# Where the expert weights are asked for: ahead of the gate's tiles on SyncE, or in pieces beside them on ScalarE

## The chip, the cores and the metric

The kernel runs on one core of a Trainium2 chip. Its time is the device time of that core in microseconds (us); lower is better. The five engines are TensorE (PE in the rows, with PEld for its weight loads), VectorE (DVE), ScalarE (ACT), GpSimd (POOL) and SyncE (SP). SyncE, ScalarE and GpSimd can each start DMA transfers; rows that end in "q" (SPq, ACTq) are an engine's DMA-issuing or control instructions.

## What is computed

Two layers over a graph of 6250 nodes with 256 features and 106,250 edges. Each layer is a graph convolution followed by a mixture of 8 experts, each with a residual. Cut to the expert part, which the change touches:

```
x = x + graph_layer_0(layernorm(x))
# layer 0 experts: top 2 of 8 by a linear gate, each expert 256 -> 512 -> 256
scores = layernorm(x) @ Wg + bg;  idx = top_k(scores, 2)
x = x + sum over the 2 chosen experts of  gelu(xn @ W1[e] + b1[e]) @ W2[e] + b2[e]
x = x + graph_layer_1(layernorm(x))
# layer 1 experts: shared hidden layer 256 -> 1024, top 1 of 8
H = gelu(xn @ W1 + b1);  probs = softmax(H @ Wg + bg);  e = argmax(probs)
x = x + probs[e] * (H @ Wd[e] + bd[e])
```

## The kernel before

The program is a row of phases, each in a block of its own. All engines meet at a barrier between two phases. Each expert layer has two phases.

The first phase, `gate_dispatch` (L660), takes the 49 tiles of 128 rows through a software pipeline of `TILES + 4 + PIECES_OF` = 59 steps. SyncE loads tile t (128 KB), four tiles ahead at most (L742). VectorE normalises it in step t + 1 (L820). In step t + 2 TensorE transposes it (L910), VectorE copies the result out (L828) and ScalarE writes the row codes and, in layer 0, a second copy of the row (L872, L874). In layer 1 TensorE then computes the hidden layer in step t + 3 (L920) and ScalarE applies GELU to it in two halves of four instructions (L883). TensorE computes the gate's scores in step t + 4 (L933). After each group of 7 tiles VectorE picks the experts and the place of each row (`select`, L758 to L803), spread over the following steps. GpSimd waits for the places of a group and scatters its rows into `xs`, the rows sorted by expert, one indirect DMA for each tile and choice (L949): 98 in layer 0 and 49 in layer 1, and then 8 that write blank rows (L954).

Before all this ScalarE takes one square root over the 49 tiles' variances (L864), and VectorE turns that into the factor that every normalisation needs (L811). So nothing of the pipeline can begin before the square root.

The second phase, `experts` (L2138), loads the sorted rows and multiplies them by the experts' weights, which have to be in the on-chip memory by then.

The weights are brought in by a `Prefetch` (L960) that is handed to the gate as `beside`. It registers its two parts with the gate's block ahead of the gate's own code: on SyncE it starts every transfer (L973), and on ScalarE it waits until all of them have landed (L978, a wait that has no row of its own). An engine runs the parts registered for it one after the other. So SyncE asks for all weights before the first tile, and ScalarE waits for all weights before the square root. Layer 0 fetches `w1` (4.2 MB in two transfers and the small `b1_experts`), `deg` (1.95 MB, used by the second phase for node degrees), `w2` (4.2 MB) and `b2` (1.05 MB), together 11.4 MB. Layer 1 fetches `w2` (`Wd`, 8.4 MB) and `b2` (1.05 MB), together 9.4 MB.

Of the kernel before, what the change touches and what calls it, by code (L numbers as in the profile page):

```python
# [17 lines left out]
P = 128  # L18
D = 256
KD = D // P  # L20
# [47 lines left out]
EXPERTS = 8  # L68
TOP0, TOP1 = 2, 1
HID0, HID1 = 512, 1024  # L70
# [13 lines left out]
XS_ROWS = (NULL + 1) * P  # L84
HELD = 4 * GROUP
PIECES_OF = 6


def static(t):
# [567 lines left out]


@phase
def gate_dispatch(c, name, x_in, mv, eps, ident, consts, wg, bg_row, top, chunks, xs, rows_id, expert, starts, w1=None, b1=None, beside=None):  # L660

    nc = c.nc
    E = EXPERTS
# [5 lines left out]
    with ExitStack() as ctx:  # L669
# [45 lines left out]
        placed = c.sem(name + "_placed")  # L715
        tailed = c.sem(name + "_tailed")
        blanked = c.sem(name + "_blanked")
        nulled = c.sem(name + "_nulled")
        filled = c.sem(name + "_filled")
        passed = c.sem(name + "_passed")  # L720
        per = 16 * GROUP * top
        block = ctx.enter_context(nc.Block())
        if beside is not None:
            beside(block)

        def own_rows(t):
            return rows[:, t % HELD, 0, D:2 * D] if whole else x[:, t % SLOT]

        def steps(body):
            for t in range(TILES + 4 + PIECES_OF):  # L730
                body(At(t, t % SLOT, None, TILES), t)
# [17 lines left out]
        def _(dve):  # L749
# [64 lines left out]
            def body(at, s):  # L814
# [18 lines left out]
                g, piece = divmod(s - 4 - GROUP, GROUP)  # L833
                if s >= 4 + GROUP and g < GROUPS and piece < PIECES_OF and s < TILES + 4:
                    select(g, piece)
            steps(body)
            for piece in range(PIECES_OF):
                select(GROUPS - 1, piece)
# [23 lines left out]
        @block.scalar  # L862
        def _(act):
            nc.scalar.activation(sd[:], mv[:, :, 1], ACT.Sqrt, bias=eps[:, 0:1]).then_inc(root, 1)  # L864
            act.wait_ge(blanked, 1)

            def body(at, s):
                if now := at(2):
                    t, v, i = now
                    act.wait_ge(normed, t + 1)  # L870
                    act.sem_inc(passed, 1)
                    last = nc.scalar.activation(rows[:, t % HELD, :, code], rows_id[:, t], ACT.Copy)  # L872
                    if top > 1:
                        last = nc.scalar.activation(rows[:, t % HELD, 1, 0:D], rows[:, t % HELD, 0, 0:D], ACT.Copy)  # L874
                    last.then_inc(addressed, 1)
                if hidden_layer and (now := at(3)):
                    t, v, i = now
                    if t >= 2:
                        act.wait_ge(gated, t - 1)
                    for n in range(2):  # L880
                        act.wait_ge(hidden, t * 2 + (n + 1))
                        for m in range(4):
                            last = nc.scalar.activation(h_t[:, v % 2, n * 4 + m], ph[v % 2 * 2 + n][:, m], ACT.Gelu,  # L883
                                                        bias=b1[:, n * 4 + m:n * 4 + m + 1])
                        last.then_inc(active, 1)
                g, piece = divmod(s - 4 - GROUP, GROUP)
                if whole and s >= 4 + GROUP and g < GROUPS and piece == 0:
                    act.wait_ge(shifted, g + 1)
                    act.sem_inc(passed, 1)
                    nc.scalar.activation(probs[:, 1], probs[:, 0], ACT.Exp).then_inc(raised, 1)  # L890
            steps(body)

        @block.tensor
        def _(pe):
# [1489 lines left out]
def weights_view(w):  # L2384
    return w.rearrange("(k p) n -> p k n", p=P)


def row_view(b, n):
    return b.rearrange("(o n) -> o n", o=1).broadcast_to([P, n])


def all_rows(b):
    e, n = b.shape
    return b.rearrange("(o e) n -> o e n", o=1).broadcast_to([P, e, n])


def program(nc, a, out):
    with ExitStack() as ctx:
        c = Core(nc, ctx)
# [5 lines left out]
        deg_in = c.dram("deg_in", [P, DEG_LEN], BF16)  # L2405
        dinv_row = c.dram("dinv_row", [NODES_PAD], FP32)
        xs = [c.dram("xs0", [XS_ROWS, ADDRESSED], FP32), c.dram("xs1", [XS_ROWS, WHOLE], FP32)]
        ys = [c.dram("ys0", [CHUNKS0 * P + TOP0 * NODES_PAD, D], FP32)]

        ident = c.sb(ctx, "ident", [P, P], FP32)  # L2410
        eps = c.sb(ctx, "eps", [P, 1], FP32)
# [10 lines left out]
        mv = c.sb(ctx, "mv", [P, TILES, 2], FP32)  # L2422
# [3 lines left out]
        rows_id = c.sb(ctx, "rows_id", [P, TILES, TOP0], FP32)  # L2426
        regions = c.sb(ctx, "regions", [P, EXPERTS], FP32)
        consts = {"ident": ident, "ones": ones, "halves": halves, "bucket": bucket, "earlier": earlier, "slots": slots, "regions": regions, "node_ids": node_ids, "iota": iota}
# [4 lines left out]
        with ExitStack() as ctx_g:  # L2433
# [5 lines left out]
            with ExitStack() as ctx_c:  # L2439
# [16 lines left out]
                with ExitStack() as ctx_o:  # L2456
# [6 lines left out]
                fetch = Prefetch(c, "l0d", [(w[k][:], weights_view(a["L0_gnn_W" + k[1:]])) for k in w]  # L2463
                                 + [(v[k][:], a["L0_gnn_" + k]) for k in v]
                                 + [(wg0[:], weights_view(a["L0_ffn_Wg"])), (bg0[:], row_view(a["L0_ffn_bg"], EXPERTS))])
# [3 lines left out]
                                beside=fetch.both, sort=sort)  # L2469
# [5 lines left out]
                        beside=lambda b: scatter.part(b, "fd", 8))  # L2475
            finish_graph(c, "o0", a["x"], agg_t, scale, shift, xn_t, w["w_res"], ident, mv, rows["x1"],
                         beside=lambda b: scatter.part(b, "o0", 6))

        with ExitStack() as ctx_f:
            expert = c.sb(ctx_f, "expert0", [1, CHUNKS0], I32)  # L2480
            starts = c.sb(ctx_f, "starts0", [1, CHUNKS0], I32)
            w1 = c.sb(ctx_f, "w1_0", [P, EXPERTS, KD * HID0 + HID0 // P], FP32)
            w2 = c.sb(ctx_f, "w2_0", [P, EXPERTS, HID0 // P, D], FP32)
            b2 = c.sb(ctx_f, "b2_0", [P, EXPERTS, D], FP32)
            deg = c.sb(ctx_f, "deg", [P, DEG_LEN], BF16)
            w1_by_k = a["L0_ffn_W1"].rearrange("e (k p) n -> k p e n", p=P)
            fetch = Prefetch(c, "l0x", [(w1[:, :, k * HID0:(k + 1) * HID0], w1_by_k[k]) for k in range(KD)]
                             + [(w1[:, :, KD * HID0:], a["b1_experts"]), (deg[:], deg_in),
                                (w2[:], a["L0_ffn_W2"].rearrange("e (k p) n -> p e k n", p=P)), (b2[:], all_rows(a["L0_ffn_b2"]))])
            gate_dispatch(c, "g0", rows["x1"], mv, eps, ident, consts, wg0, bg0, TOP0, CHUNKS0, xs[0], rows_id, expert, starts,  # L2490
                          beside=fetch.both)
            degrees = Degrees(c, ctx_f, deg, dinv, dinv_row, ident, iota)
            experts(c, "x0", xs[0], ys[0], CHUNKS0, expert, starts, ident, HID0, w1, None, w2, b2, slots=slots, degrees=degrees,
                    units=Spread(scatter, "x0u", CHUNKS0 // UNITS))

        w1 = c.sb(ctx, "w1_1", [P, KD, HID1], FP32)
        b1 = c.sb(ctx, "b1_1", [P, HID1 // P], FP32)
        wg = c.sb(ctx, "wg1", [P, HID1 // P, EXPERTS], FP32)
        bg = c.sb(ctx, "bg1", [P, EXPERTS], FP32)
        with ExitStack() as ctx_g:  # L2500
# [3 lines left out]
                      beside=lambda b: scatter.part(b, "m0", SORTS))  # L2504
            w = {k: c.sb(ctx_g, "s" + k, [P, KD, D], FP32) for k in ("W", "W1", "W2")}
            v = {k: c.sb(ctx_g, "s" + k, [P, KD], FP32) for k in ("b", "b1")}
            b2 = c.sb(ctx_g, "sb2", [P, D], FP32)
            dinv_b = c.sb(ctx_g, "dinv_b", [P, NODES_PAD], FP32)
            fetch = Prefetch(c, "l1d", [(w[k][:], weights_view(a["L1_gnn_" + k])) for k in w] + [(v[k][:], a["L1_gnn_" + k]) for k in v]
                             + [(b2[:], row_view(a["L1_gnn_b2"], D)), (dinv_b[:], row_view(dinv_row, NODES_PAD)),  # L2510
                                (wg[:], weights_view(a["L1_ffn_Wg"])), (bg[:], row_view(a["L1_ffn_bg"], EXPERTS)),
                                (w1[:], weights_view(a["L1_ffn_W1"])), (b1[:], a["b1_cols"])])
# [3 lines left out]
        with ExitStack() as ctx_f:  # L2516
            expert = c.sb(ctx_f, "expert1", [1, CHUNKS1], I32)
            starts = c.sb(ctx_f, "starts1", [1, CHUNKS1], I32)
            w2 = c.sb(ctx_f, "w2_1", [P, EXPERTS, HID1 // P, D], FP32)
            b2 = c.sb(ctx_f, "b2_1", [P, EXPERTS, D], FP32)  # L2520
            rows_code = c.sb(ctx_f, "rows_code", [P, TILES, TOP1], FP32)
            load_all(c, "code", [(rows_code[:], a["rows_code"])])
            fetch = Prefetch(c, "l1x", [(w2[:], a["L1_ffn_Wd"].rearrange("e (k p) n -> p e k n", p=P)), (b2[:], all_rows(a["L1_ffn_bd"]))])
            gate_dispatch(c, "g1", rows["x3"], mv, eps, ident, consts, wg, bg, TOP1, CHUNKS1, xs[1], rows_code, expert, starts, w1, b1,
                          beside=fetch.both)
            experts(c, "x1", xs[1], out, CHUNKS1, expert, starts, ident, HID1, w1, b1, w2, b2, slots=slots)


# [30 lines left out]
```

## Time and profile before

| | us |
|---|---|
| median of three runs | 4379.49 (4375.1 to 4379.93) |
| the profiled execution, its own time | 4371.08 |
| its span, from the first to the last instruction | 4369.3 |
| TensorE busy | 3288.5 (75%) |
| VectorE busy | 2390.8 (55%) |
| GpSimd busy | 2279.7 (52%) |
| ScalarE busy | 897.2 (21%) |

The profiled execution is 8.4 us below the median of the three runs. Busy shares are averages over all phases. The change touches only the two gate phases, so the rows below are taken from these stretches of the span: the gate of layer 0 from about 1579 us to about 1783 us, and the gate of layer 1 from about 3590 us to about 3945 us.

### The profile page before, as it was taken

How to read it: one execution, taken by the hardware profiler on the slowest of the kernel's cores; microseconds unless marked ns; L12 is line 12 of the kernel's file. 1: busy time of each engine (PE TensorE's matmuls, PEld its weight loads, DVE VectorE, ACT ScalarE, POOL GpSimd, SP SyncE). 2: the span in 40 equal slices, each digit the busy share in tenths (PEclk: the TensorE clock that was granted, in tenths of full speed). 3: DMA queues.
4: the chain of work that ended last, by engine and by line, in shares of the span. 5: the costliest groups of instructions: out<-in, count | busy, mean ns of one | idle time of the engine just before them, and what ended most of it. 6: DMA issues, size and time to landing. Idle time of an engine off the chain costs nothing. (4 is left out here: it accounts for less than half of the span.)

```text
span 4369.3 us, 77162 instructions
## 1 busy us (share of the span) xinstructions
PE 3288.5 (75%) x18935; PEld 2532.3 (58%) x18936; DVE 2390.8 (55%) x5998; ACT 897.2 (21%) x2636; POOL 2279.7 (52%) x2253
## 2 busy tenths in 40 slices
PE   5378788888887966699951666666666678988999
PEld 5245455555554555699941444444444478987998
DVE  6678787878886355477764444444444361221222
ACT  0123232323232231122210000000000024432332
POOL 0177777777776527444442777777777500121111
PEclk9689898989998975799975777777777699988999
DMA  2644554544444174222247333333333442122221
GB/s 99 206 125 129 128 134 128 134 127 132 130 129 124 54 225 140 64 63 63 64 146 258 106 106 106 106 106 106 106 106 106 87 153 86 57 87 60 56 55 45
DMA packets 447827, 485.07 MB, mean 111 GB/s; under 512 B 184329, under 2 KB 360506, under 8 KB 446842
## 3 DMA queue, kind: packets, MB, share of 16 engines
q0 software_dynamic: 106192, 274.75, 21.3%
q1 hardware_dynamic: 234224, 127.92, 11.3%
q10 hardware_dynamic: 107194, 79.88, 6.2%
q8 instruction: 92, 1.51, 0.1%
q14 instruction: 125, 1.02, 0.1%
HBM read 388.51 MB, written 93.76 MB: 110 GB/s over the span
## 5 line engine op out<-in xcount | busy, mean ns | idle before, releaser
L1760 POOL DMA_INDIRECT e_rows<-xn,e_rec x832 | 907.6, 1091 | 481.4 <-DMA e_rec<-rec 251.0
L1841 PE MATMUL e_pa<-e_rows,e_pick 128*128 x1928 | 712.6, 528 | 516.2 <-DVE e_pick L1785 498.1
L1760 POOL DMA_INDIRECT e_rows<-y,e_rec x868 | 823.0, 948 | 355.8 <-issue 204.4
L1841 PEld LDWEIGHTS e_pa<-e_rows,e_pick 128*128 128x128 f32 x1928 | 466.1, 261 | 762.2 <-issue 689.0
L1841 PE MATMUL e_pa<-e_msg,e_pick 128*128 128x256 f32 x1856 | 580.4, 439 | 203.7 <-DVE e_msg L1781 196.3
L1841 PEld LDWEIGHTS e_pa<-e_msg,e_pick 128*128 128x128 f32 x1856 | 345.4, 207 | 413.3 <-DVE e_msg L1781 237.7
L1785 DVE TENSOR_SCALAR e_pick<-node_ids,e_rec 128x128 f32 x964 | 295.3, 373 | 456.1 <-SPq L1716 233.8
L949 POOL DMA_INDIRECT xs<-g_rows,g_place x147 | 141.5, 963 | 514.4 <-DVE g_place L798 400.7
L2241 PE MATMUL x_po<-w,x_ht 128*128 x1744 | 403.1, 379 | 0.0
L1538 ACT ACTIVATE so_pick_lo<-iota,so_minus_lo 128x128 bf16<-128x128 f32 x832 | 249.8, 387 | 612.3 <-PE so_py L1553 432.6
L1830 PE MATMUL e_pe<-w_edge,e_attr 64*128 64x256 f32 x1856 | 354.1, 461 | 2.1 <-DVE so_moved L1087 2.1
L2241 PEld LDWEIGHTS x_po<-w,x_ht 128*128 128x128 f32 x1744 | 319.1, 190 | 36.7
L1781 DVE TENSOR_TENSOR e_msg<-e_rows,e_pe 128x512 f32<-128x512 f32 x464 | 315.9, 681 | 20.5 <-PE e_pe L1830 19.7
L1793 DVE TENSOR_TENSOR agg<-agg,e_pa 128x256 f32 x482 | 201.5, 418 | 200.1 <-PE e_pa L1841 198.3
L2316 DVE TENSOR_TENSOR x_y<-x_po,b 128x256 f32<-128x256 f32 x162 | 68.8, 425 | 409.1 <-PE x_po L2241 409.1
L609 ACT ACTIVATE o_h<-o_pb,o_b_both 128x128 f32<-128x128 f32 x98 | 30.6, 364 | 1205.2 <-PE o_pb L645 1205.2
L1793 DVE TENSOR_TENSOR agg_t<-agg_t,e_pa 128x256 f32 x464 | 194.7, 420 | 147.7 <-PE e_pa L1841 143.5
L2285 POOL DMA_INDIRECT out<-x_y,x_rows_at x56 | 53.7, 959 | 370.9 <-DVE x_y L2321 364.3
L1830 PEld LDWEIGHTS e_pe<-w_edge,e_attr 64*128 64x128 f32 x1856 | 151.1, 199 | 151.8 <-issue 138.6
L1778 DVE TENSOR_TENSOR e_pick<-node_ids,e_rec 128x256 f32 x464 | 196.4, 423 | 61.0 <-issue 31.1
L2285 POOL DMA_INDIRECT ys<-x_y,x_rows_at x106 | 102.9, 971 | 219.9 <-DVE x_y L2316 212.7
L2231 PE MATMUL x_ph<-x_xt,w 128*128 128x128 f32 x1792 | 211.7, 277 | 0.0
(305 smaller groups left out, 4825.6 us busy)
## 6 DMA issues: line engine op xcount, KB each, us to landing
e_attr<-in_attr_pairs ACTq DMA_DIRECT2D x464, 64.0 KB
x_x<-xs SPq DMA_DIRECT2D x56, 258.0 KB, 3.0
e_rows<-y,e_rec POOLq DMA_INDIRECT x868
x_x<-xs SPq DMA_DIRECT2D x106, 130.0 KB
so_ids<-ids_src ACTq DMA_DIRECT2D x64, 208.0 KB
e_rows<-xn,e_rec POOLq DMA_INDIRECT x832
m_r<-ys SPq DMA_DIRECT2D x14, 896.0 KB, 14.7
w<-in_L_ffn_Wd SPq DMA_DIRECT2D x1, 8192.0 KB
```

The costliest lines, as they stand in the source:

```text
L949: pool.indirect_dma_start(out=xs, out_offset=bass.IndirectOffsetOnAxis(ap=place[:, t, k:k + 1], axis=0), in_=rows[:, t % HELD, k], in_offs ...
L1538: last = nc.scalar.activation(self.pick_lo[:, v, j], self.consts["iota"][:, 0:P], ACT.Abs, bias=self.minus_lo[:, h, a:a + 1])
L1760: pool.indirect_dma_start(out=rows[:, u, k], out_offset=None, in_=table, in_offset=bass.IndirectOffsetOnAxis(ap=rb[:, u, k, row_word:row_w ...
L1778: nc.vector.tensor_tensor(pick[:, u % 2], node_ids[:, bass.ds(shift, P)].unsqueeze(1).broadcast_to([P, PAIR, P]), ids[:, :, 1].bitcast(FP3 ...
L1781: nc.vector.tensor_tensor(msg[:, u % 2], rows[:, bass.ds(slot, 1)].rearrange("p o k d -> p (o k) d"), pe_edge[u % 2][:, :, 0:D], ALU.mult) ...
L1785: last = nc.vector.tensor_scalar(pick[:, u % 2, k], node_ids[:, bass.ds(shift, P)], ids[:, k, 0:1].bitcast(FP32), ids[:, k, 2:3].bitcast(F ...
L1793: nc.vector.tensor_tensor(at_tile, at_tile, pa[u % 2][:, 0:D].rearrange("p (k n) -> p k n", k=KD), ALU.add).then_inc(added, 1)
L1830: last = nc.tensor.matmul(pe_edge[u % 2][:, k, 0:D], at[q, u], w_edge[q], start=True, stop=True)
L1841: last = nc.tensor.matmul(pa[u % 2][:, 0:D], pick[:, u % 2, k], moving, start=k == 0, stop=k == PAIR - 1)
L2231: last = nc.tensor.matmul(ph[v][b][:, m % 4], w, x_t[:, v, k], start=k == 0, stop=k == KD - 1)
L2241: last = nc.tensor.matmul(po[v][:, 0:D], h_t[:, v, m], w2[:, bass.ds(e, 1), m].rearrange("p o n -> p (o n)"), start=m == 0, stop=m == kh - 1)
L2285: pool.indirect_dma_start(out=ys, out_offset=bass.IndirectOffsetOnAxis(ap=rows_at[:, n:n + 1], axis=0), in_=y[:, u], in_offset=None).then_ ...
```

## The change

The `Prefetch` of both expert layers is gone. The same arrays are passed to the gate as a list `late`, and ScalarE starts one transfer of the list at the end of its part of steps 8, 11, 14 and so on. Its wait for all of them now stands behind the last step. `w2` is cut by expert: 8 transfers of 512 KB in layer 0 and 8 of 1 MB in layer 1. In layer 0 the list has 13 entries (the two parts of `w1`, `b1_experts`, eight parts of `w2`, `b2`, `deg`; steps 8 to 44), in layer 1 it has 9 (steps 8 to 32).

```diff
+LATE = 8
-def gate_dispatch(..., w1=None, b1=None, beside=None):
+def gate_dispatch(..., w1=None, b1=None, late=()):
...
+        fetched = c.sem(name + "_fetched")
...
         block = ctx.enter_context(nc.Block())
-        if beside is not None:
-            beside(block)
...
                     nc.scalar.activation(probs[:, 1], probs[:, 0], ACT.Exp).then_inc(raised, 1)
+                n, rest = divmod(s - LATE, 3)
+                if n >= 0 and not rest and n < len(late):
+                    act.dma_start(*late[n]).then_inc(fetched, 16)
             steps(body)
+            act.wait_ge(fetched, 16 * len(late))
...
-            fetch = Prefetch(c, "l0x", [(w1[:, :, k * HID0:(k + 1) * HID0], w1_by_k[k]) for k in range(KD)]
-                             + [(w1[:, :, KD * HID0:], a["b1_experts"]), (deg[:], deg_in),
-                                (w2[:], a["L0_ffn_W2"].rearrange("e (k p) n -> p e k n", p=P)), (b2[:], all_rows(a["L0_ffn_b2"]))])
+            late = ([(w1[:, :, k * HID0:(k + 1) * HID0], w1_by_k[k]) for k in range(KD)] + [(w1[:, :, KD * HID0:], a["b1_experts"])]
+                    + [(w2[:, e], a["L0_ffn_W2"][e].rearrange("(k p) n -> p k n", p=P)) for e in range(EXPERTS)]
+                    + [(b2[:], all_rows(a["L0_ffn_b2"])), (deg[:], deg_in)])
...
-            fetch = Prefetch(c, "l1x", [(w2[:], a["L1_ffn_Wd"].rearrange("e (k p) n -> p e k n", p=P)), (b2[:], all_rows(a["L1_ffn_bd"]))])
+            late = ([(w2[:, e], a["L1_ffn_Wd"][e].rearrange("(k p) n -> p k n", p=P)) for e in range(EXPERTS)]
+                    + [(b2[:], all_rows(a["L1_ffn_bd"]))])
```

SyncE at the start of layer 0's gate, before. `w_0` is `w1` and later `w2`, `b_0` is `b2`, and `g_x` is a tile:

```order
L968 UNCONDITIONAL_BRANCH
L973 DMA w_0<-in_L_ffn_W 128x8x512 x2
L973 DMA w_0<-in_b_experts 128x8x4
L973 DMA deg<-deg_in 128x7632
L973 DMA w_0<-in_L_ffn_W 128x32x256
L973 DMA b_0<-in_L_ffn_b 128x2048
L733 UNCONDITIONAL_BRANCH
L742 DMA g_x<-x 128x256 x49
L745 DMA xs<-g_blank 128x260
```

SyncE at the same place, now; the first row belongs to the phase before:

```order
L423 DMA o_x<-in_x 128x256
L395 UNCONDITIONAL_BRANCH
L732 UNCONDITIONAL_BRANCH
L741 DMA g_x<-x 128x256 x49
L744 DMA xs<-g_blank 128x260
```

The six transfers that stood ahead of the first tile are gone from SyncE; the tiles are the first thing that it does in this phase.

ScalarE at the start of layer 0's gate, before. The branch at L976 is where it enters the `Prefetch`'s wait, the one at L862 where it enters the gate's own code:

```order
L394 UNCONDITIONAL_BRANCH
L976 UNCONDITIONAL_BRANCH
L862 UNCONDITIONAL_BRANCH
L864 ACTIVATE g_sd<-mv,eps 128x49
L872 ACTIVATE g_rows<-rows_id 128x2
L874 ACTIVATE g_rows<-g_rows 128x256
L872 ACTIVATE g_rows<-rows_id 128x2
```

ScalarE at the same place, now:

```order
L395 UNCONDITIONAL_BRANCH
L861 UNCONDITIONAL_BRANCH
L863 ACTIVATE g_sd<-mv,eps 128x49
L871 ACTIVATE g_rows<-rows_id 128x2
L873 ACTIVATE g_rows<-g_rows 128x256
L871 ACTIVATE g_rows<-rows_id 128x2
L873 ACTIVATE g_rows<-g_rows 128x256
```

The wait's block is gone ahead of the square root (L864 before, L863 now).

ScalarE in layer 1's gate around the sixth tile's GELUs, before. `g_ht` rows are the eight GELU instructions of a tile, and `rows_code` rows write the code of a later tile:

```order
L872 ACTIVATE g_rows<-rows_code 128x1
L883 ACTIVATE g_ht<-g_ph,b_1 128x128 x8
L872 ACTIVATE g_rows<-rows_code 128x1
L883 ACTIVATE g_ht<-g_ph,b_1 128x128 x8
L872 ACTIVATE g_rows<-rows_code 128x1
L883 ACTIVATE g_ht<-g_ph,b_1 128x128 x8
```

ScalarE at the same place, now. `w_1` is layer 1's `w2`, here the part of one expert:

```order
L871 ACTIVATE g_rows<-rows_code 128x1
L882 ACTIVATE g_ht<-g_ph,b_1 128x128 x8
L871 ACTIVATE g_rows<-rows_code 128x1
L882 ACTIVATE g_ht<-g_ph,b_1 128x128 x8
L871 ACTIVATE g_rows<-rows_code 128x1
L882 ACTIVATE g_ht<-g_ph,b_1 128x128 x8
L892 DMA w_1<-in_L_ffn_Wd 128x8x256
L871 ACTIVATE g_rows<-rows_code 128x1
```

A transfer now stands between the sixth tile's GELUs and the next tile's; the same pattern comes nine times in layer 1, every third step, and thirteen times in layer 0 between the copies of two tiles.

## Rows read from the trace of the kernel before

**Rows 1.** Timeline of layer 0's gate: start, duration, engine, line, instruction, idle before.

```profile
1579.34 1.02 SPq L973 DMA_DIRECT2D w<-in_L_ffn_W  x2
...
1580.45 0.11 DVE L809 COPY g_carry<-regions 128x8 f32<-128x8 f32 x1
...
1603.30 28.43 SPq L742 DMA_DIRECT2D g_x<-x  x19
1611.11 0.34 ACT L864 ACTIVATE g_sd<-mv,eps 128x49 f32<-128x49 f32 x1 [39.75 <-DMA b<-in_L_ffn_b]
1611.55 0.47 DVE L811 RECIPROCAL g_rs<-g_sd 128x49 f32<-128x49 f32 x1 [31.00 <-ACT g_sd L864]
1612.06 0.73 DVE L820 TENSOR_SCALAR g_rows<-g_x,mv,g_rs 128x256 f32<-128x256 f32 x2
...
1618.73 0.20 ACT L872 ACTIVATE g_rows<-rows_id 128x2 f32<-128x2 f32 x1 [0.84 <-DVE g_rows L820]
...
1622.77 0.20 ACT L872 ACTIVATE g_rows<-rows_id 128x2 f32<-128x2 f32 x1 [0.84 <-DVE g_rows L820]
...
1637.48 0.96 POOL L949 DMA_INDIRECT xs<-g_rows,g_place  x1 [71.27 <-DVE g_scores L832]
...
1770.60 0.96 POOL L954 DMA_INDIRECT xs<-g_blank,g_tail  x1 [0.30 <-issue]
```

**Rows 2.** Waits in both gates: total us, times, longest us.

```profile
DVE g_rs L811 <- ACT g_sd L864: 31.0, 1, 31.0
...
DVE g_rs L811 <- ACT g_sd L864: 26.2, 1, 26.2
```

**Rows 3.** Timeline of layer 1's gate.

```profile
3589.65 0.38 SPq L973 DMA_DIRECT2D w<-in_L_ffn_Wd  x1
...
3590.08 18.70 SPq L973 DMA_DIRECT2D b<-in_L_ffn_bd  x1
...
3590.91 0.11 DVE L809 COPY g_carry<-regions 128x8 f32<-128x8 f32 x1
...
3616.74 0.34 ACT L864 ACTIVATE g_sd<-mv,eps 128x49 f32<-128x49 f32 x1 [36.05 <-DMA b<-in_L_ffn_bd]
...
3617.69 0.73 DVE L820 TENSOR_SCALAR g_rows<-g_rows,mv,g_rs 128x256 f32<-128x256 f32 x2
...
3633.76 1.14 ACT L883 ACTIVATE g_ht<-g_ph,b 128x128 f32<-128x128 f32 x4 [0.58 <-PE g_ph L920]
...
3637.57 1.14 ACT L883 ACTIVATE g_ht<-g_ph,b 128x128 f32<-128x128 f32 x4 [2.58 <-PE g_ph L920]
...
3639.09 1.85 PE L933 MATMUL g_pg<-wg,g_ht 128*128 128x8 f32 x16
```

**Rows 4.** Stretches: each engine's busy time, granted clock, DMA share, GB/s.

```profile
1560.00:1565.00 5.00, 5.00 (x46) 4.88 (x44) 4.53 (x14) 3.84 (x10) 3.83 (x4) 1.00 0.88 239
...
1578.00:1580.00 2.00, 0.00 (x0) 0.00 (x0) 1.05 (x12) 0.00 (x0) 0.00 (x0) 0.50 0.00 0
...
1585.00:1590.00 5.00, 0.00 (x0) 0.00 (x0) 0.00 (x0) 0.00 (x0) 0.00 (x0) 0.50 1.05 387
...
1660.00:1670.00 10.00, 9.95 (x47) 8.87 (x46) 5.94 (x28) 2.55 (x10) 7.65 (x8) 0.50 0.60 178
...
3586.00:3588.00 2.00, 0.00 (x0) 0.00 (x0) 0.42 (x7) 0.00 (x0) 0.00 (x0) 0.50 0.00 0
...
3740.00:3760.00 20.00, 20.00 (x184) 20.00 (x182) 3.56 (x14) 11.93 (x38) 6.62 (x7) 1.00 0.33 120
```

**Rows 5.** Layer 0's edge phase: a stretch, and GpSimd's indirect DMA in it.

```profile
185.00:190.00 5.00, 0.00 (x0) 0.00 (x0) 4.97 (x3) 0.00 (x0) 3.80 (x4) 0.50 1.03 232
...
188.78 0.95 POOL L1760 DMA_INDIRECT e_rows<-xn,e_rec  x1 [0.30 <-issue]
```

**Rows 6.** Tile loads of layer 1's gate (duration ns; landing us).

```profile
L742 SPq DMA_DIRECT2D g_rows<-x x49: 319/320/441, 3608.8 to 3865.8; - x49
...
DMA to landing us min/median/max: 1.9/2.0/8.1
```

**Rows 7.** Timeline of ScalarE's queue between the layers.

```profile
2293.13 3.67 ACTq L331 DMA_DIRECT2D x<-m_z  x1
```

More of the change, by code:

```diff
@@ L659, in gate_dispatch @@
 @phase
-def gate_dispatch(c, name, x_in, mv, eps, ident, consts, wg, bg_row, top, chunks, xs, rows_id, expert, starts, w1=None, b1=None, beside=None):
+def gate_dispatch(c, name, x_in, mv, eps, ident, consts, wg, bg_row, top, chunks, xs, rows_id, expert, starts, w1=None, b1=None, late=()):
     nc = c.nc
@@ L2486, in program @@
             w1_by_k = a["L0_ffn_W1"].rearrange("e (k p) n -> k p e n", p=P)
-            fetch = Prefetch(c, "l0x", [(w1[:, :, k * HID0:(k + 1) * HID0], w1_by_k[k]) for k in range(KD)]
-                             + [(w1[:, :, KD * HID0:], a["b1_experts"]), (deg[:], deg_in),
-                                (w2[:], a["L0_ffn_W2"].rearrange("e (k p) n -> p e k n", p=P)), (b2[:], all_rows(a["L0_ffn_b2"]))])
+            late = ([(w1[:, :, k * HID0:(k + 1) * HID0], w1_by_k[k]) for k in range(KD)] + [(w1[:, :, KD * HID0:], a["b1_experts"])]
+                    + [(w2[:, e], a["L0_ffn_W2"][e].rearrange("(k p) n -> p k n", p=P)) for e in range(EXPERTS)]
+                    + [(b2[:], all_rows(a["L0_ffn_b2"])), (deg[:], deg_in)])
             gate_dispatch(c, "g0", rows["x1"], mv, eps, ident, consts, wg0, bg0, TOP0, CHUNKS0, xs[0], rows_id, expert, starts,
-                          beside=fetch.both)
+                          late=late)
             degrees = Degrees(c, ctx_f, deg, dinv, dinv_row, ident, iota)
@@ L2522, in program @@
             load_all(c, "code", [(rows_code[:], a["rows_code"])])
-            fetch = Prefetch(c, "l1x", [(w2[:], a["L1_ffn_Wd"].rearrange("e (k p) n -> p e k n", p=P)), (b2[:], all_rows(a["L1_ffn_bd"]))])
+            late = ([(w2[:, e], a["L1_ffn_Wd"][e].rearrange("(k p) n -> p k n", p=P)) for e in range(EXPERTS)]
+                    + [(b2[:], all_rows(a["L1_ffn_bd"]))])
             gate_dispatch(c, "g1", rows["x3"], mv, eps, ident, consts, wg, bg, TOP1, CHUNKS1, xs[1], rows_code, expert, starts, w1, b1,
-                          beside=fetch.both)
+                          late=late)
             experts(c, "x1", xs[1], out, CHUNKS1, expert, starts, ident, HID1, w1, b1, w2, b2, slots=slots)
```

## The prediction

> **What bounds the kernel now.** The busy shares mix phases with different limits, so I first took the waits inside the two gate phases, then the timeline at the start of each, and then the stretches with their clock and DMA share. The reader is to see one thing in all three. VectorE's reciprocal waits for ScalarE's square root, 31.0 us in layer 0 and 26.2 us in layer 1 [rows 2]. The timeline says why: the square root itself comes after 39.75 and 36.05 us of idle time that end when the last weight transfer lands [rows 1, 3]. Nothing else can run: TensorE, VectorE, ScalarE and GpSimd all have 0.00 busy from 1585 to 1590 us while the DMA engines move 387 GB/s [rows 4]. SyncE is held too: its first tile load of layer 0 is issued at 1603.30, behind the weights [rows 1].
>
> After the start, the two gates have different limits. In layer 0 GpSimd is the chain to the end: from 1637.48 to the last issue at 1770.60 it issues 106 indirect DMAs (2 x 49 + 8), so one each (1770.60 - 1637.48) / 105 = 1.27 us, without a gap [rows 1]. Its start hangs on the first group of 7 tiles, 1637.48 - 1612.06 = 25.4 us after the first normalisation. In layer 1 TensorE is the limit: 20.00 of 20 us busy [rows 4]. In both, whatever moves the first tile earlier moves the end of the phase earlier by as much, provided that the pace behind it stays.
>
> **Removed: the wait ahead of the square root.** Layer 0: VectorE is through with its preparation (the copy at 1580.45 + 0.11) and needs about 0.5 us for the reciprocal up to the first normalisation (1611.55 to 1612.06), so it could begin at 1581.1. The first tile would be issued at 1579.34, where the weights are now, and land a median of 2.0 us later [rows 1, 6], with its 0.3 us of issue at about 1581.6. The tile is then the last to come. So 1612.06 becomes 1581.6: 30.5 us gone. Layer 1: preparation ends at 3590.91 + 0.11, plus 0.5 gives 3591.5; the tile issued at 3589.65 lands at about 3591.8 [rows 3, 6]. So 3617.69 becomes 3591.8: 25.9 us gone. Sum: 56.4 us. What is late next is the tile load, then VectorE's memsets; neither can be passed.
>
> **Added: the same bytes during the gate.** 11.4 MB in layer 0 and 9.4 MB in layer 1 take 29 and 24 us at 387 GB/s. In layer 1 a part of 1 MB needs 2.7 us and one is asked for every 3 tiles; the DMA engines are 0.33 busy in a stretch with scatters [rows 4]. I cost that at nothing. In layer 0 the requests of steps 8 and 11 are 2.1 MB each and 1622.77 - 1618.73 = 4.0 us apart (1.35 us for each step), from 7 us after the first tile on [rows 1]. Together with tiles (128 KB in 1.35 us, 97 GB/s) they fill the engines for about 4.2 MB / 290 GB/s = 14.5 us. Tile loads are issued four steps, 5.4 us, ahead. If a load takes 4 us in that stretch, nothing is lost. If it takes 8.1 us, as the one that was queued behind weights on SyncE's own queue did [rows 6], each four tiles lose about 3 us, and the stretch holds two such rounds: 6 us. Below nothing I exclude: a load does not become shorter than with idle engines. I take 1 us, near the lower end: in the phase before the gate the engines were 0.88 busy at 239 GB/s with loads, stores and scatters together, and TensorE still had 5.00 of 5 us [rows 4].
>
> The Trainium skill's page "DMA: Bandwidth & Descriptors", section "Issuing engines are not separate DMA queues", says that DMAs from ScalarE, SyncE and GpSimd run on the same 16 DMA engines and interleave, so that another queue brings no bandwidth. By that rule the move to ScalarE's queue does not speed any transfer up; taken strictly against the change, the 53 us of transfer would come back as a longer gate and the sum would be near 0. The 0.60 DMA share at 178 GB/s in layer 0's gate [rows 4] speaks for room instead, by which the sum stays.
>
> GpSimd's pace could suffer from the load as well, from 1637 us on, when the eight 512 KB parts come. In layer 0's edge phase it issued indirect DMAs of 0.95 us with 0.30 between them while the DMA share was 1.03 [rows 5]; in the gate one takes 0.96. I take 0.
>
> **Added: the issue on ScalarE.** In layer 0 ScalarE has 2.55 busy in 10 us [rows 4] and only GpSimd reads its results, which are a group ahead; even a transfer that holds ScalarE for 10 us is covered there. If that cover were gone, the scatter of a group would wait for the row codes. In layer 1 ScalarE's GELUs feed TensorE. One tile's second half starts at 3633.76 and ends at 3634.90, the next half starts at 3637.57, and the scores that need the first are computed at 3639.09 [rows 3]. So an issue has some 2.4 us of idle time and then 4.2 us until TensorE must wait: 6.6 us in all. The rows bound an issue between 0.38 us (the 8.4 MB one) and 18.70 us (the next one, stuck behind it) [rows 3]; on ScalarE's queue it took 3.67 us under load [rows 7]. I take up to 3.67, so nothing on the path; a gain is excluded, since something is only added. The final wait is passed long before GpSimd's chain ends: layer 0's last request is at step 44, 59 us after the first tile at 1.35 us a step and 119 us at half that pace, and its 1.95 MB need 5 us; GpSimd's last issue comes 1770.60 - 1612.06 = 159 us after the first tile [rows 1].
>
> **The clock.** The shorter pause could leave TensorE faster at the start. It does not: the granted clock is already 0.50, the 1.2 GHz level, by 1578 to 1580 us and by 3586 to 3588 us [rows 4], before the new starting points of 1581.6 and 3591.8.
>
> **Sum.** 30.5 + 25.9 - 1 = 55.4 us. Against the profiled execution's own time that is 4371.1 - 55.4 = 4315.7 us. That execution is 8.4 us faster than the median of the runs shown, so for a median I subtract from the median: 4379.5 - 55.4 = 4324 us.
>
> **Rivals.**
> - Given back in layer 0's first steps: the two 2.1 MB transfers starve the tile loads. For it: 8.1 us against 2.0 [rows 6]. Against it: that load shared one queue with the weights and stood behind them; now it has its own. Time: 6 us in place of 1, and some more for the row codes, 4324 + 5 to 12 = 4329 to 4336.
> - The bytes come back in full (the skill's rule, strictly): the gate would have to be bound by DMA. At 0.60 of about 160 us it uses at most 96 us, and 29 more still fit [rows 4]. If it were so: 4379.5, no change.
> - Slower: ScalarE is held at each transfer in layer 1 until the one before has drained, as SyncE was for 18.70 us [rows 3]. Past 6.6 us TensorE waits; eight times (18.70 - 6.6) = 97 us, less the 55 won, is about 4421. It decides against the change from some 13 us an issue on (6.6 + 56 / 9). Against it: SyncE stood behind 8.4 MB; here 1 MB goes ahead, and it had three tiles' time.
> - Faster than forecast: TensorE's clock rises during layer 0's gate, which is at 0.50 throughout [rows 4] although TensorE is 9.95 of 10 busy. VectorE is 5.94 of 10 busy there, so the first 17 steps of 1.35 us could lose four tenths at most: 9 us more, 4315. Nothing in the change calls for it.
>
> **Chances.** Forecast 0.80 (4316 to 4333), given back in part 0.10, bytes back in full 0.02, ScalarE held 0.03, faster clock 0.05. Runs of before spread over 5 us, and the profiled one lies a further 4 below, so the range is 4312 to 4338: it leaves out the slower rival, no change, and the edge of the first. About 0.2% (9 us) is what a measurement of this kernel can tell from no change. Faster by more than that: 0.95; within: 0.02; slower: 0.03.
>
> **What would show it.** In the changed profile: the square root within 1 us of VectorE's first memsets in both gates, the first normalisation 2 to 2.5 us after the first tile's issue, GpSimd's first scatter about 25 us after that with a pace of 1.27 us, TensorE at 20.00 of 20 us in layer 1's gate, and ScalarE's transfers of under 4 us there. I am wrong if the first scatter comes over 30 us after the first normalisation, if VectorE waits for tile loads between steps 8 and 20, or if TensorE shows idle time before the scores (L933 before) that ends on ScalarE.

## The result: the first tiles come 30 and 26 us sooner, and the gates keep it

The changed kernel takes 4319.92 us (median of four runs, 4316.41 to 4328.02), beside 4377.3 us for the kernel before (median of four runs). The ratio is 0.9876 [0.9854, 0.9899]. The forecast was 4324, with a range of 4312 to 4338. The profiled execution took 4316.41 us with a span of 4314.6, which is 54.7 us less than the span before; the sum said 55.4.

Read first the start of layer 0's gate in the timeline of the changed kernel (start, duration, engine, line, instruction, idle before). It answers to [rows 1].

```profile
1581.53 31.20 SPq L741 DMA_DIRECT2D g_x<-x  x24
1581.56 0.34 ACT L863 ACTIVATE g_sd<-mv,eps 128x49 f32<-128x49 f32 x1 [8.16 <-PEq L142]
1581.66 0.28 DVE L804 MEMSET g_blank<- 128x260 f32 x1 [0.91 <-PEq L142]
...
1582.78 0.47 DVE L810 RECIPROCAL g_rs<-g_sd 128x49 f32<-128x49 f32 x1
1583.61 0.83 DVE L819 TENSOR_SCALAR g_rows<-g_x,mv,g_rs 128x256 f32<-128x256 f32 x2 [0.36 <-DMA g_x<-x]
...
1590.34 0.41 ACTq L892 DMA_DIRECT2D w<-in_L_ffn_W  x1
...
1594.37 0.40 ACTq L892 DMA_DIRECT2D w<-in_L_ffn_W  x1
...
1597.43 0.41 DVE L819 TENSOR_SCALAR g_rows<-g_x,mv,g_rs 128x256 f32<-128x256 f32 x1 [0.86 <-DMA g_x<-x]
...
1609.36 0.96 POOL L952 DMA_INDIRECT xs<-g_rows,g_place  x1 [39.58 <-DVE g_place L802]
...
1742.67 0.96 POOL L957 DMA_INDIRECT xs<-g_blank,g_tail  x1 [0.30 <-issue]
```

SyncE's first instruction in the gate is now a tile load, and the square root starts with it. The reciprocal waits for nobody, and the first normalisation waits 0.36 us for its tile. The root comes 0.1 us ahead of VectorE's first memset. Counted from SyncE's first issue in the phase, the first normalisation comes after 2.1 us (32.7 before), the first scatter after 27.8 (58.1 before) and GpSimd's last issue after 161.1 (191.3 before). The lead is thus 30.6, 30.3 and 30.1 us: all but 0.5 us of what was won at the start is still there at the end.

The same view of layer 1's gate, up to the first load of sorted rows in the next phase, answers to [rows 3].

```profile
3561.06 37.26 SPq L741 DMA_DIRECT2D g_rows<-x  x13
3561.08 0.34 ACT L863 ACTIVATE g_sd<-mv,eps 128x49 f32<-128x49 f32 x1 [9.14 <-PEq L142]
...
3563.07 0.41 DVE L819 TENSOR_SCALAR g_rows<-g_rows,mv,g_rs 128x256 f32<-128x256 f32 x1
...
3882.23 0.96 POOL L957 DMA_INDIRECT xs<-g_blank,g_tail  x1 [0.30 <-issue]
...
3891.73 1.51 SPq L2210 DMA_DIRECT2D x_x<-xs  x2
```

And the end of the same gate in the kernel before, for the comparison:

```profile
3936.77 0.96 POOL L954 DMA_INDIRECT xs<-g_blank,g_tail  x1 [0.30 <-issue]
...
3946.68 1.51 SPq L2207 DMA_DIRECT2D x_x<-xs  x2
```

The first normalisation comes 2.0 us after the gate's first issue, where it came after 28.0: 26.0 us. GpSimd's last issue comes after 321.2 in place of 347.1: 25.9 us. The next phase follows it by 9.5 us now and 9.9 before.

The waits of layer 1's gate say the same from TensorE's side (total us, times, longest us). This is the kernel before, and below it the changed one:

```profile
PE g_pt L910 <- DVE g_rows L820: 36.3, 1, 36.3
```

```profile
PE g_pt L913 <- DVE g_rows L819: 10.4, 1, 10.4
```

TensorE's idle time ahead of its first tile goes from 36.3 to 10.4 us, and no wait of TensorE on ScalarE has come in (its other waits in this gate are 6.0 and 0.4 us, both on VectorE; before, 5.9 and 0.4). The two gates give 30.1 and 25.9, together 56.0 us. The span shows 54.7; the other 1.3 us lie outside the gates: layer 0's gate begins 2.2 us later in this execution, and the stretches between and behind the gates are 0.8 us shorter.

The stretches of the changed kernel (busy time of TensorE, its weight loads, VectorE, ScalarE and GpSimd; granted clock; DMA share; GB/s) answer to [rows 4].

```profile
1595.00:1600.00 5.00, 4.81 (x23) 3.93 (x22) 3.21 (x15) 1.53 (x6) 0.00 (x0) 0.50 1.06 381
...
1640.00:1660.00 20.00, 18.19 (x81) 15.96 (x80) 13.84 (x66) 4.59 (x18) 15.35 (x16) 0.50 0.87 282
...
3700.00:3720.00 20.00, 20.00 (x183) 20.00 (x183) 7.25 (x36) 8.13 (x32) 0.00 (x0) 1.00 0.37 122
```

The weights' bytes now flow beside work. From 1595 to 1600 us the DMA engines move 381 GB/s, nearly the 387 of the empty pause before [rows 4], and TensorE is busy 4.81 of 5 us. The granted clock is 0.50, the 1.2 GHz level, in layer 0's gate as before. In layer 1 TensorE is busy 20.00 of 20 us at the upper level while pieces of 1 MB arrive.

### The profile page after: what moved, and what is told of

Same layout as the page of the kernel before. It is cut to its first block and busy times, and to the rows that moved or that the text cites. A ratio compares the mean times of both kernels' runs of the same rounds, so it can differ in the third digit from the quotient of the medians.

```text
span 4314.6 us, 77176 instructions
## 1 busy us (share of the span) xinstructions
PE 3291.4 (76%) x18935; PEld 2528.7 (59%) x18936; DVE 2391.3 (55%) x5998; ACT 897.5 (21%) x2636; POOL 2290.8 (53%) x2253
## 5 line engine op out<-in xcount | busy, mean ns | idle before, releaser
L1763 POOL DMA_INDIRECT e_rows<-xn,e_rec x832 | 917.8, 1103 | 474.7 <-DMA e_rec<-rec 240.5
L610 ACT ACTIVATE o_h<-o_pb,o_b_both 128x128 f32<-128x128 f32 x98 | 30.6, 364 | 1205.9 <-PE o_pb L646 1205.9
```

Of the source, the lines that this page charges most:

```text
L1763: pool.indirect_dma_start(out=rows[:, u, k], out_offset=None, in_=table, in_offset=bass.IndirectOffsetOnAxis(ap=rb[:, u, k, row_word:row_w ...
```

## The experiments

Theory: the weights held the first tile in two ways at once, by ScalarE's wait ahead of the square root and by their place ahead of the tiles on SyncE's queue, and each hold alone is about 30 us long in layer 0 and 26 in layer 1. The rivals are that one of the two did it all; that the spreading of the requests, their size or their start matters; and that ScalarE's issue is on the path.

**One half each.** The first kernel moves only the wait; SyncE still asks for all weights ahead of the tiles, in the items of before.

```diff
         def _(sp):
+            for item in late:
+                sp.dma_start(*item).then_inc(fetched, 16)
...
-                if n >= 0 and not rest and n < len(late):
-                    act.dma_start(*late[n]).then_inc(fetched, 16)
             steps(body)
             act.wait_ge(fetched, 16 * len(late))
```

> Only ScalarE's wait is moved behind the last step; SyncE still asks for all weights ahead of the tiles, in the items of before. My theory (both the wait and the place of the weights on SyncE's queue hold the first tile): the first tile of layer 0 is still issued near 1603 us and lands near 1611, in layer 1 some 19 us after the first weight request and 8 us in flight; gain 0 to 2 us against before, about 4375 us. Rival (the wait alone was the cost): the full 57 us, about 4320.

Measured: 4374.11 us, ratio 1.0003 [0.9993, 1.0012]. Its timeline at the start of layer 0's gate:

```profile
1582.31 0.34 ACT L866 ACTIVATE g_sd<-mv,eps 128x49 f32<-128x49 f32 x1 [7.93 <-PEq L142]
...
1583.54 0.47 DVE L813 RECIPROCAL g_rs<-g_sd 128x49 f32<-128x49 f32 x1
...
1592.07 14.07 SPq L735 DMA_DIRECT2D b<-in_L_ffn_b  x1
1606.19 9.51 SPq L744 DMA_DIRECT2D g_x<-x  x6
1614.26 0.74 DVE L822 TENSOR_SCALAR g_rows<-g_x,mv,g_rs 128x256 f32<-128x256 f32 x2 [30.25 <-DMA g_x<-x]
```

The reciprocal is as early as in the changed kernel, and nothing is won: the wait has gone from the square root to the tile, 30.25 us against 31.0 [rows 2] (25.69 against 26.2 in layer 1). SyncE's first tile load is issued at 1606.19, when the weights have let it go.

The second kernel moves only the queue: ScalarE asks for everything and waits for it ahead of its root, and SyncE begins with tiles.

```diff
         def _(act):
+            for item in late:
+                act.dma_start(*item).then_inc(fetched, 16)
+            act.wait_ge(fetched, 16 * len(late))
             nc.scalar.activation(sd[:], mv[:, :, 1], ACT.Sqrt, bias=eps[:, 0:1]).then_inc(root, 1)
```

> Only the queue is changed: ScalarE asks for all weights at once, in the items of before, and still waits for them ahead of the square root; SyncE begins with the tiles. My theory: the square root comes as late as before, gain within 2 us of none, about 4377 us. Rival (the tiles' place behind the weights was the cost): the full gain, about 4320.

Measured: 4377.19 us, ratio 1.0005 [0.9995, 1.0014]. The same stretch:

```profile
1582.08 35.46 SPq L741 DMA_DIRECT2D g_x<-x  x6
...
1593.70 13.61 ACTq L864 DMA_DIRECT2D b<-in_L_ffn_b  x1
1615.35 0.34 ACT L866 ACTIVATE g_sd<-mv,eps 128x49 f32<-128x49 f32 x1 [41.38 <-DMA b<-in_L_ffn_b]
1615.79 0.47 DVE L810 RECIPROCAL g_rs<-g_sd 128x49 f32<-128x49 f32 x1 [32.49 <-ACT g_sd L866]
```

The tiles are asked for at once, and the root waits. So neither half alone shows a gain (their intervals leave at most 3 us), and both together are worth 57 us: two waits of nearly one length stood beside each other, and each hid the other.

**The gates apart.** The change in layer 0's gate alone; layer 1 keeps its old form.

```diff
-            late = ([(w2[:, e], a["L1_ffn_Wd"][e].rearrange("(k p) n -> p k n", p=P)) for e in range(EXPERTS)]
-                    + [(b2[:], all_rows(a["L1_ffn_bd"]))])
+            fetch = Prefetch(c, "l1x", [(w2[:], a["L1_ffn_Wd"].rearrange("e (k p) n -> p e k n", p=P)), (b2[:], all_rows(a["L1_ffn_bd"]))])
```

> The change in layer 0's gate alone; layer 1's gate is as before. If the two gains are independent: 30.4 us of the 57, about 4347 us. If one gate's gain is given back in the other or in a later phase: not near 4347.

Measured: 4347.89 us, ratio 0.9931 [0.9915, 0.9948], 27 us under the kernel before (4375.07); the ratio is worth 30 us, with an interval of 23 to 37. The expected 30.4 fits. The trace is sharper: layer 0's gate takes 161.6 us from its first issue to GpSimd's last, where it took 191.3, so 29.7 us are won there by this part of the change alone. Layer 1's gate, in its old form, takes 353.3 us against 347.1 in the profile before. TensorE is busy for 298.4 us there with the same 2562 matmuls that took 292.6, and the granted clock drops towards 0.50 four times in the midst of TensorE's work (at about 3706, 3750, 3832 and 3876 us; before, twice, at about 3814 and 3858). The kernel that moves only the queue, which wins nothing in layer 0, has a gate of 353.6 us as well, so these 6 us are no sign that layer 0's gain is given back; with one profile of each, their cause stays open.

**Spreading.** Both halves, but all pieces asked for right behind the square root.

```diff
             act.wait_ge(blanked, 1)
+            for item in late:
+                act.dma_start(*item).then_inc(fetched, 16)
...
-                n, rest = divmod(s - LATE, 3)
-                if n >= 0 and not rest and n < len(late):
-                    act.dma_start(*late[n]).then_inc(fetched, 16)
```

> The change, but with all pieces asked for at once on ScalarE right behind the square root. The wait and the queue are as in the change, only the spreading is undone. My theory: the first tile still comes 2 us after the start, the tile loads interleave with 31 us of full DMA in layer 0 and lose 0 to 12 us there, and in layer 1 ScalarE is held by its own requests for some 18 us while its first GELU is due 7 us after the start, 12 us lost: 4332 to 4344 us. Rival A (spreading is worth nothing): 4320. Rival B (tile loads queue behind all weights whatever the queue): gain gone, about 4375.

Measured: 4338.13 us, ratio 0.9914 [0.9898, 0.9931], so 18 us of the 57 are lost, within the expected 4332 to 4344. Both rivals fall: spreading is worth something, and the tile loads don't queue behind all the weights, since VectorE waits at most 1.9 us for one of them ahead of layer 0's first scatter. The timeline of layer 1's gate shows where:

```profile
3567.45 19.47 ACTq L866 DMA_DIRECT2D w<-in_L_ffn_Wd  x8
...
3586.95 2.65 ACTq L866 DMA_DIRECT2D b<-in_L_ffn_bd  x1
...
3591.36 2.17 ACT L884 ACTIVATE g_ht<-g_ph,b 128x128 f32<-128x128 f32 x8
...
3593.59 3.58 PE L935 MATMUL g_pg<-wg,g_ht 128*128 128x8 f32 x16 [13.99 <-ACT g_ht L884]
```

Nine requests hold ScalarE for some 22 us, its GELUs start at 3591.36, and TensorE waits 13.99 us for them. The gate grows by more than that: it takes 340.1 us from its first issue to GpSimd's last, 18.9 more than the changed kernel's 321.2. The rest is in the matmuls themselves. Here are the stretches of layer 1's gate, first in the changed kernel and then in this one:

```profile
3561.00:3883.00 322.00, 292.71 (x2562) 291.83 (x2562) 83.83 (x377) 135.93 (x463) 54.53 (x57) 0.93 0.28 97
```

```profile
3566.00:3907.00 341.00, 297.37 (x2562) 296.42 (x2562) 83.97 (x377) 135.46 (x463) 54.71 (x57) 0.91 0.26 92
```

The same 2562 matmuls keep TensorE busy for 4.7 us more, at a lower mean granted clock (0.91 against 0.93): after the pause the 16 score products take 3.58 us.

In layer 0 the first scatter comes 31.3 us after the first tile's issue in place of 27.8, that is 3.5 us later. The waits ahead of it (total us, times, longest us):

```profile
ACT g_rows L873 <- issue: 26.4, 1, 26.4
...
DVE g_rows L819 <- DMA g_x<-x: 8.5, 10, 1.9
```

The profile puts GpSimd's wait down to the rows that the held ScalarE copies (the last line below). The scatter's places tell otherwise. Here they are, in the changed kernel and then in this one, with the last of the seven copies that the first group needs (L875 at 1612.71):

```profile
1608.37 0.16 DVE L802 TENSOR_TENSOR g_place<-g_most 128x7 int32<-128x7 f32 x1
```

```profile
1612.71 0.40 ACT L875 ACTIVATE g_rows<-g_rows 128x256 f32<-128x256 f32 x1
...
1613.78 0.16 DVE L802 TENSOR_TENSOR g_place<-g_most 128x7 int32<-128x7 f32 x1
...
1614.78 0.95 POOL L951 DMA_INDIRECT xs<-g_rows,g_place  x1 [45.05 <-ACT g_rows L875]
...
1634.17 0.96 POOL L951 DMA_INDIRECT xs<-g_rows,g_place  x1 [1.81 <-DVE g_place L802]
```

The first scatter follows the end of its places by 0.83 us in the changed kernel (1609.36) and by 0.84 us here, so the places were late, and with them VectorE, which waited ten times for a tile load (once of them, 0.5 us, for the first). ScalarE's copy was done 0.8 us before the places. The second group's places were late again, by 1.81 us at 1634.17, and layer 0's gate takes 165.9 us in place of 161.1: 4.7 us.

Both gates together lose 18.9 + 4.7 = 23.6 us in the profiled executions, whose spans differ by 24.1; the medians differ by 18.2. The profiled execution is the slowest of its four here (4340.52) and the fastest of its four for the changed kernel (4316.41).

**Start and stride.** Two kernels change one number each: the first request at step 20 in place of 8, and one request in each step in place of each third.

```diff
-LATE = 8
+LATE = 20
```

> The change with the first request at step 20 in place of 8, behind the first group's way to GpSimd. If the tile loads' waits for the weights (1.5 us of idle VectorE before the first scatter in the changed kernel) are on the path, the first scatter of layer 0 comes 0.4 to 1.5 us earlier after the first tile's issue (27.8 us there), which is too little for the time: within 0.2% of the changed kernel, 4318 to 4322 us. If contention with the weights cost more than is seen: some us more.

```diff
-                n, rest = divmod(s - LATE, 3)
+                n, rest = divmod(s - LATE, 1)
```

> The change with a request in each step from 8 on, in place of each third: in layer 0 11.4 MB are asked for in 13 steps. It doubles the suspected contention: the DMA engines are full from about 10 to 40 us after the first tile, and tile loads wait. My theory: the first scatter of layer 0 comes 1 to 4 us later than in the changed kernel (all requests at once cost 3.5 us there), nothing in layer 1, since 1 MB in a step of 5.5 us is half of what the engines carry: 4321 to 4324. Rival (spreading matters in layer 1 too): 5 us or more.

Measured: 4315.2 us, ratio 0.9864 [0.9846, 0.9881], for the start at step 20, and 4318.3, ratio 0.9876 [0.9859, 0.9894], for the stride of one. VectorE's waits for tile loads ahead of the first scatter, in the order changed kernel, step 20, stride of one:

```profile
DVE g_rows L819 <- DMA g_x<-x: 1.5, 3, 0.9
```

```profile
DVE g_rows L819 <- DMA g_x<-x: 0.4, 1, 0.4
```

```profile
DVE g_rows L819 <- DMA g_x<-x: 1.9, 3, 1.2
```

From the first tile's issue to the first scatter it is 27.8, 27.5 and 28.2 us. Each of the three counts includes the very first tile's 0.4 us, which has no weights ahead of it. So the weights cost VectorE 1.1 us in two pieces in the changed kernel, nothing with the start at step 20 and 1.5 us with the stride of one. The direction is as expected, but both effects are smaller than expected: the first scatter comes 0.3 us earlier (0.4 to 1.5 expected) and 0.4 later (1 to 4 expected), and both medians lie below the expected ranges (4318 to 4322 and 4321 to 4324). Neither shift reaches the end: from the first issue to GpSimd's last, layer 0's gate takes 161.0 to 161.4 us and layer 1's 321.2 to 321.6 in the profiles of all six runs with these starts and strides, the two below and the one with 8 requests for each part included. The start at step 20 stood 4.7 us below the changed kernel's median, so both ran once more beside each other:

> The change itself, beside the variant with the later first request, for a comparison of the two on one chip: 0.9876 of before.

> The change with the first request at step 20. The profile has its first scatter 0.4 us earlier after the first tile's issue; so its time should equal the change's within what can be told. If the 4 us between the two medians so far (4315.2 and 4319.9) are real, it is 0.1% below the change here too.

Measured: 4319.8 us, ratio 0.9882 [0.9865, 0.9898], and 4319.97, ratio 0.9886 [0.987, 0.9903]. There is no difference that these runs can tell, so the 4.7 us was spread between runs. No version beat the changed kernel.

**ScalarE's issue in layer 1.** Each expert's 1 MB is asked for in 8 requests of 128 KB, and then in 32 of 32 KB, in the same step.

```diff
-                    act.dma_start(*late[n]).then_inc(fetched, 16)
+                    for item in late[n]:
+                        act.dma_start(*item).then_inc(fetched, 16)
```

> The change with each expert's 1 MB in layer 1 cut into 8 requests of 128 KB, issued one after the other: 8 x 0.37 = 3.0 us of ScalarE's time each third step. My theory (6.6 us of slack between ScalarE and TensorE): no difference, 4320 us within 0.2%. Rival (ScalarE's issue time is on the path): 8 x 2.6 = 21 us slower.

> As before, with 32 requests of 32 KB for each expert (32 partitions by 1 KB): 32 x 0.37 = 12 us of ScalarE's time each third step. My theory (6.6 us of slack, then TensorE waits): 8 x (12 - 6.6) = 43 us slower than the changed kernel, 4363 us. Rival A (issue time is on the path from the first us): 8 x 11.6 = 93 us, 4413. Rival B (ScalarE's requests never hold TensorE): 4320.

Measured: 4319.7 us, ratio 0.9878 [0.9861, 0.9896], with 8 requests. At a median of 453 ns they hold ScalarE for about 3.6 us (4.5 at the first part), and this costs nothing, as expected. The requests of both kernels (8, then 32 for each part):

```profile
L893 ACTq DMA_DIRECT2D w<-in_L_ffn_Wd x64: 333/453/1185, 3594.7 to 3717.7; - x64
```

```profile
L893 ACTq DMA_DIRECT2D w<-in_L_ffn_Wd x256: 317/443/1761, 3597.6 to 3813.4; - x128
```

With 32 requests: 4398.6, ratio 1.0056 [1.0038, 1.0074]. That is 78.7 us over the changed kernel, between the expected 43 and the 93 of rival A, so the expectation was too low. One part of the latter's timeline:

```profile
3598.48 15.40 ACTq L893 DMA_DIRECT2D w<-in_L_ffn_Wd  x30
...
3602.94 1.85 PE L937 MATMUL g_pg<-wg,g_ht 128*128 128x8 f32 x16
...
3614.02 0.20 ACT L871 ACTIVATE g_rows<-rows_code 128x1 f32<-128x1 f32 x1 [15.27 <-issue]
...
3616.34 3.59 PE L937 MATMUL g_pg<-wg,g_ht 128*128 128x8 f32 x16 [7.71 <-ACT g_ht L882]
```

Its waits in that gate, and its stretches around this pause:

```profile
ACT g_rows L871 <- issue: 118.8, 8, 15.7
...
PE g_pg L937 <- ACT g_ht L882: 57.8, 8, 10.4
```

```profile
3600.00:3605.00 5.00, 5.00 (x47) 5.00 (x47) 0.31 (x3) 0.00 (x0) 0.00 (x0) 1.00 0.30 82
...
3610.00:3615.00 5.00, 0.00 (x0) 0.00 (x0) 0.00 (x0) 0.98 (x5) 0.00 (x0) 0.62 0.24 66
...
3620.00:3625.00 5.00, 5.00 (x25) 5.00 (x25) 0.88 (x3) 1.04 (x4) 0.00 (x0) 0.51 0.09 26
```

Held for 16.2 us (15.40 and two requests ahead of it), ScalarE makes TensorE wait 7.71 us, so the slack was 8.5 us; counted from the end of ScalarE's last GELU, which still ran during the first two requests, it was 15.27 - 7.71 = 7.6. The expectation had 12 us and 6.6. The eight waits sum to 57.8 us, but the gate grew by more. From its first issue to GpSimd's last it takes 411.6 us, 90.4 more than the changed kernel's 321.2; the profiled execution is the slowest of its four (4406.14), so this is more than the 78.7 of the medians. The stretches show where the rest went: the granted clock is 1.00 before the pause, 0.62 in it and still 0.51 from 3620 to 3625 us, when TensorE is busy again. The 16 score products take 3.59 us from 3616.34 against 1.85 before the pause. Over the whole gate:

```profile
3562.00:3974.00 412.00, 325.33 (x2562) 322.93 (x2562) 83.66 (x377) 133.88 (x463) 54.22 (x57) 0.84 0.23 76
```

The same 2562 matmuls keep TensorE busy for 325.3 us in place of 292.7, at a mean granted clock of 0.84 against 0.93. These 32.6 us and the 57.8 of waits are the 90.4. The expectation had no term for the slower matmuls.

## Why the prediction was right

- **Wait removed, layer 0 (30.5 us).** Measured 30.6 at the first normalisation and 30.1 at GpSimd's last issue. The forecast that the tile load would come last held too: 0.36 us of VectorE's idle time ends on it.
- **Wait removed, layer 1 (25.9 us).** Measured 26.0 and 25.9. Here the tile was not the last to come: the first normalisation waits for no load and follows the reciprocal. The two had been forecast 0.3 us apart, so the sum doesn't feel it.
- **Tile loads in layer 0 (1 us).** Named as a sign of being wrong, VectorE's wait for tiles between steps 8 and 20 did occur: 0.86 us at 1597.43 and 0.25 after it, behind the two 2.1 MB requests. The first scatter came 25.75 us after the first normalisation against 25.4 [rows 1], so some 0.3 us reached GpSimd, and 0.5 (30.6 - 30.1) its last issue. The term was about twice too large, and my sign was too strict: a short wait of an engine with slack is no loss. The bound of 6 us wasn't reached even with all pieces at once (4.7 us by GpSimd's last issue).
- **GpSimd's pace (no loss).** (1742.67 - 1609.36) / 105 = 1.27 us, with the DMA share at 0.87 from 1640 to 1660 us. The final wait was passed early, as forecast: layer 0's last request went out at 1665.0.
- **ScalarE's issue (no loss).** Its requests in layer 1 (duration ns min/median/max, first and last start):

```profile
L892 ACTq DMA_DIRECT2D w<-in_L_ffn_Wd x8: 374/374/385, 3595.8 to 3715.6; - x8
```

  They are far below the 3.67 us taken. The slack was put at 6.6 us and showed as 7.6 to 8.5 in one pause, by the way of counting. The rival that ScalarE is held is a real mechanism: it appeared with all pieces at once and with 32 requests for each part. One request of 1 MB in 17.1 us ((3715.6 - 3595.8) / 7) doesn't call it up.
- **Bytes back in full.** Excluded: 57 us were won with the same bytes. The Trainium skill's page "DMA: Bandwidth & Descriptors", section "Issuing engines are not separate DMA queues", says that issuing from another engine saves only the issuing engine's time, which it calls usually small. The traces agree that no bandwidth comes of it (381 GB/s against 387). That time was not small here: with the weights ahead of it on SyncE's queue the first tile load of layer 0 was issued at 1606.19, 23.9 us after the first weight request, and with the weights on ScalarE's queue at 1582.08, together with it.
- **Clock.** 0.50 through layer 0's gate, as forecast; the rival that it rises fell.
- **Sum.** 55.4 forecast; 54.7 in the span of the profiled executions, 57.4 by the medians (4377.3 - 4319.92), 51.7 by those of a later set of runs on another chip (4371.54 - 4319.8). Such differences are within the spread between executions, some 12 us among four runs of the changed kernel. Of the 4 us between the forecast 4324 and the measured 4319.92, about 2 are the kernel before, whose median came out at 4377.3 in place of 4379.5, and 2 the gain (57.4 for 55.4). The range of 4312 to 4338 holds all of the first rival (4329 to 4336), not all but its edge as the prediction says, so a time inside the range would not have proved the forecast; the first scatter, 25.75 us after the first normalisation, speaks against that rival.

## What to carry to other kernels

When a wait is to be removed, ask what arrives at the same time beside it: here two holds of nearly the same length (30 us in layer 0, 26 in layer 1) hid each other, and only an edit that lifted both could show a gain. A large transfer that is needed late belongs behind the small ones needed now, and in pieces instead of all at once: all at once cost 18 us of the 57, while the step of the first piece and the stride made no difference that the times can tell. ScalarE's queue served for this; no run spread the pieces on SyncE's queue between the tiles, so it isn't shown that another queue is needed. What counts on the issuing engine is how long it is held against the slack of what it feeds: 3.6 us of requests cost nothing here, and 16.2 us cost a pause and then a slower clock, which was over a third of the loss (32.6 of 90.4 us).

## What the runs showed of the hardware

- The size of a transfer hardly shows in how long its request holds the engine: asked for back to back on ScalarE, 443 ns (median) for 32 KB and 453 for 128 KB; apart from each other, 374 for 1 MB on ScalarE and 320 for a 128 KB tile on SyncE [rows 6]. What lies ahead of it does: eight requests of 1 MB without a gap hold ScalarE for 19.47 us; their 8.4 MB take 21.7 us at 387 GB/s [rows 4].
- A pause in TensorE's work costs more than its length where the clock falls with it: eight waits of 57.8 us in all went with 90.4 us of a longer gate, and one of 13.99 us with 18.9.
- The granted clock also falls without a pause: in layer 1's gate of the changed kernel it is 0.50 from 3760 to 3764 us, with TensorE busy throughout from 3754 on. Why isn't shown.
- GpSimd's indirect DMAs kept 0.96 us and 0.30 between them with the DMA engines 0.87 busy.
